# One 1 MB transfer per weight unit, and six output units in plain float32 instead of split float32r

### What does this kernel compute?

```python
qkv = silu(x @ qkv_w.T)                         # 32 heads of 128
scores = q k^T * decay;  y = scores v           # causal decay per head
z = sigmoid(x @ gate_w.T) * norm_w * rmsnorm(y)
x = layernorm(x + z @ out_w.T)
q, k, v = x @ Wq, ctx @ Wk, ctx @ Wv            # q and k rotated; 32 q heads, 8 kv heads
x = layernorm(x + softmax(mask(q k^T / sqrt(128))) v @ Wo)
x = layernorm(x + (silu(x @ wg.T * s) * (x @ wu.T * s)) @ wd.T * s)
```

### Which lines change?

Each unit is loaded in one transfer. Only the first four are cut: units 0 and 1 in four chunks, units 2 and 3 in two, each with a semaphore of its own, and TensorE waits for each chunk of units 0 and 1. The set of whole units gains the last self output unit and the cross output units 0, 1, 2, 3 and 7. For these ScalarE makes no w_hi, VectorE no w_lo and no low part of the activations; for the cross units ScalarE copies the heads to yx_full, and for the self unit TensorE reads y itself. The rest of the diff is the counting of semaphores that follows from it, and a path for whole feed-forward units (w_cast) that no unit takes.

```diff
-WHOLE = {UNIT["q", 0], UNIT["k", 0]}
+WHOLE = {UNIT[name] for name in (("q", 0), ("k", 0), ("out", GROUPS - 1), ("outx", 0), ("outx", 1), ("outx", 2),
+                                   ("outx", 3), ("outx", GROUPS - 1))}
 SPLIT = [n for n in range(len(UNITS)) if n not in WHOLE]
+PIECES = {0: [slice(k, k + 1) for k in range(KC)], 1: [slice(k, k + 1) for k in range(KC)],
+          2: [slice(0, 2), slice(2, 4)], 3: [slice(0, 2), slice(2, 4)]}
+def is_whole(name):
+    return UNIT[name] in WHOLE
...
+    yx_full = [sb(f"yx_full{n}", [P, GROUP, SEQ], over="decay_sb", skip=2 * n) for n in range(OUT_LAG - 1)]
...
-    def wait_loaded(eng, n, h):
-        eng.wait_ge(raw_in[n % RING][h], 16 * (n // RING + 1))
+    def wait_loaded(eng, n, k):
+        if n in PIECES:
+            j = [rows.start <= k < rows.stop for rows in PIECES[n]].index(True)
+            eng.wait_ge(piece_in[n][j], 16)
+        else:
+            eng.wait_ge(raw_in[n % RING], 16 * (n // RING + (n % RING not in PIECES)))
...
-                for h, rows in enumerate(halves(n)):
-                    if n >= RING and h == 0:
-                        sp.wait_ge(unit_used, n - RING + 1)
+                if n >= RING:
+                    sp.wait_ge(unit_used, n - RING + 1)
+                for j, rows in enumerate(PIECES.get(n, [slice(0, unit_shape(n)[0])])):
...
-                    sp.dma_start(dst, src).then_inc(raw_in[n % RING][h], 16)
+                    sp.dma_start(dst, src).then_inc(piece_in[n][j] if n in PIECES else raw_in[n % RING], 16)
...
             def z_hi(g):
                 wait_out_of_turn(act, ("z", g))
+                if is_whole(("out", g)):
+                    return
...
+                if is_whole(("outx", i)):
+                    nc.scalar.activation(yx_full[i % len(yx_hi)][:, :, :], heads_of(y_ps), ACT.Copy)\
+                        .then_inc(yx_full_done, 1)
+                    return
...
             def z_lo(g):
-                dve.wait_ge(y_hi_done, g + 1)
+                if is_whole(("out", g)):
+                    return
...
             def yx_lo_of(i):
-                dve.wait_ge(y_hi_done, GROUPS + i + 1)
+                if is_whole(("outx", i)):
+                    return
...
+                    if n in PIECES and n in WHOLE:
+                        wait_loaded(pe, n, rows.start + m)
                     ins = nc.tensor.matmul(bank, left, right, start=(first and m == 0),
                                            stop=(last and m == len(high + low) - 1))
...
-                y_parts = (None, hi[g % len(hi)], lo[g % len(lo)])
+                y_parts = (yx_full[g % len(yx_full)] if cross else y, hi[g % len(hi)], lo[g % len(lo)])
```

More of the change, by code:

```diff
@@ L106, with splits_before, wholes_before @@
 FFN_START = UNIT["f_gate", 0]
-WHOLE = {UNIT["q", 0], UNIT["k", 0]}
+WHOLE = {UNIT[name] for name in (("q", 0), ("k", 0), ("out", GROUPS - 1), ("outx", 0), ("outx", 1), ("outx", 2),
+                                   ("outx", 3), ("outx", GROUPS - 1))}
 SPLIT = [n for n in range(len(UNITS)) if n not in WHOLE]
+COPIED = [n for n in range(len(UNITS)) if n not in WHOLE or n >= FFN_START]
+PIECES = {0: [slice(k, k + 1) for k in range(KC)], 1: [slice(k, k + 1) for k in range(KC)],
+          2: [slice(0, 2), slice(2, 4)], 3: [slice(0, 2), slice(2, 4)]}
+def is_whole(name):
+    return UNIT[name] in WHOLE
+def splits_before(kind, g):
+    return sum(not is_whole((kind, i)) for i in range(g))
+def wholes_before(kind, g):
+    return g - splits_before(kind, g)
+OUT_SPLITS = splits_before("out", GROUPS)
 LO_STEPS = [UNIT[name] for name in (("v", 1), ("gate", 1), ("v", 6), ("gate", 6), ("kx", 0), ("kx", 0))]
@@ L156, in build @@
     w_hi = sb("w_hi", [P, RING, KC * DIM], FP32R)
+    w_cast = sb("w_cast", [P, RING, KC * DIM], over="w_hi")
     x_raw = sb("x_raw", [P, KC, SEQ])
@@ L235, in build @@
     consts_in, table_in, norm_w_in, scales_in = (sem(n) for n in ("consts_in", "table_in", "norm_w_in", "scales_in"))
-    raw_in = [[sem(f"raw_in{s}_{h}") for h in range(2)] for s in range(RING)]
+    raw_in = [sem(f"raw_in{s}") for s in range(RING)]
+    piece_in = {n: [sem(f"piece_in{n}_{j}") for j in range(len(PIECES[n]))] for n in PIECES}
     stored = sem("stored")
@@ L257, in build @@
     y_lo_done = sem("y_lo_done")
+    yx_full_done = sem("yx_full_done")
     onehot_done = sem("onehot_done")
@@ L366, in hi_of @@
             def hi_of(n, h):
-                if n in WHOLE:
+                if n not in COPIED:
                     return
-                wait_loaded(act, n, h)
                 rows = halves(n)[h]
+                wait_loaded(act, n, rows.start)
                 src = slot_rows(raw, n, rows)
                 src = src.bitcast(INT32) if n >= FFN_START else src
-                nc.scalar.activation(slot_rows(w_hi, n, rows), src, ACT.Copy).then_inc(hi_done, 1)
+                dst = slot_rows(w_cast if n in WHOLE else w_hi, n, rows)
+                nc.scalar.activation(dst, src, ACT.Copy).then_inc(hi_done, 1)
             next_half = [0]
@@ L606, in lo_of @@
                     return
-                dve.wait_ge(hi_done, 2 * SPLIT.index(n) + h + 1)
+                dve.wait_ge(hi_done, 2 * COPIED.index(n) + h + 1)
                 rows = halves(n)[h]
@@ L640, in scale_z @@
                 wait_turned(dve, ("z", g))
-                if g >= 1:
-                    dve.wait_ge(y_lo_done, g)
+                if g >= 1 and is_whole(("out", g - 1)):
+                    wait_used(dve, ("out", g - 1))
+                elif g >= 1:
+                    dve.wait_ge(y_lo_done, splits_before("out", g))
                 heads = slice(g * GROUP, (g + 1) * GROUP)
@@ L649, in z_lo @@
             def z_lo(g):
-                dve.wait_ge(y_hi_done, g + 1)
+                if is_whole(("out", g)):
+                    return
+                dve.wait_ge(y_hi_done, splits_before("out", g) + 1)
                 nc.vector.tensor_tensor(y_lo[g % 2][:, :, :], y[:, :, :], y_hi[g % 2][:, :, :].bitcast(FP32),
@@ L823, in yx_lo_of @@
             def yx_lo_of(i):
-                dve.wait_ge(y_hi_done, GROUPS + i + 1)
+                if is_whole(("outx", i)):
+                    return
+                dve.wait_ge(y_hi_done, OUT_SPLITS + splits_before("outx", i) + 1)
                 n = i % len(yx_hi)
@@ L904, in wait_unit @@
             def wait_unit(n, h):
-                if n in WHOLE:
-                    wait_loaded(pe, n, h)
+                if n in WHOLE and n >= FFN_START:
+                    pe.wait_ge(hi_done, 2 * COPIED.index(n) + h + 1)
+                elif n in WHOLE:
+                    wait_loaded(pe, n, halves(n)[h].start)
                 else:
@@ L920, in products @@
                     some = slice(0, rows_of(k))
-                    hi, lo, full = (slot_rows(t, n, rows)[some, k - rows.start, :] for t in (w_hi, w_lo, raw))
+                    whole = w_cast if n >= FFN_START else raw
+                    hi, lo, full = (slot_rows(t, n, rows)[some, k - rows.start, :] for t in (w_hi, w_lo, whole))
                     if n in WHOLE:
@@ L956, in output @@
                 n, g = UNIT[name], name[1]
-                pe.wait_ge(y_lo_done, g + 1 + (GROUPS if name[0] == "outx" else 0))
-                hi, lo = (yx_hi, yx_lo) if name[0] == "outx" else (y_hi, y_lo)
-                y_parts = (None, hi[g % len(hi)], lo[g % len(lo)])
+                cross = name[0] == "outx"
+                if not is_whole(name):
+                    pe.wait_ge(y_lo_done, (OUT_SPLITS if cross else 0) + splits_before(name[0], g) + 1)
+                elif cross:
+                    pe.wait_ge(yx_full_done, wholes_before("outx", g) + 1)
+                else:
+                    wait_out_of_turn(pe, ("z", g))
+                hi, lo = (yx_hi, yx_lo) if cross else (y_hi, y_lo)
+                y_parts = (yx_full[g % len(yx_full)] if cross else y, hi[g % len(hi)], lo[g % len(lo)])
                 for h in (0, 1) if half is None else (half,):
@@ L1086, in cross_times_v @@
                     wait_out_of_bank(pe, ("vx", i // GROUP))
-                pe.wait_ge(gated, GROUPS) if i == 0 else pe.wait_ge(y_lo_done, GROUPS + i)
+                if i == 0:
+                    pe.wait_ge(gated, GROUPS)
+                elif is_whole(("outx", i - 1)):
+                    pe.wait_ge(yx_full_done, wholes_before("outx", i))
+                else:
+                    pe.wait_ge(y_lo_done, OUT_SPLITS + splits_before("outx", i))
                 nc.tensor.matmul(y_ps[:, :], vx[:, i, :], p_t[:, :, :], start=True, stop=True).then_inc(y_done, 1)
```

### Where does the old version spend its time?

How to read it: one execution, slowest core, us unless ns; L and a number is a source line. 1 busy time by engine, 2 the same in 40 slices (tenths; PEclk the granted TensorE clock), 3 DMA queues, 4 the chain that set the end, 5 groups by cost and what they waited for, 6 DMA issues and landing times.

```text
span 293.9 us, 3601 instructions; the slowest of 8 cores (285.4 to 293.9 us)
## 1 busy us (share of the span) xinstructions
PE 261.2 (89%) x1234; PEld 204.8 (70%) x1234; DVE 239.2 (81%) x308; ACT 210.2 (72%) x352; POOL 0.4 (0%) x5
## 2 busy tenths in 40 slices
PE   5886998995899999999999986989599999999991
PEld 3354777784788888888888864667477676658981
DVE  2038687983978989889997999999999999769944
ACT  6747786865786969879896979276777675849730
POOL 0000000000000000000000000000000000000000
PEclk9799999999599999999999999899779999999998
DMA  6999999999999999999999999265447777374000
GB/s 114 309 261 328 321 292 353 339 275 321 294 287 340 308 321 319 298 357 289 337 362 305 272 336 308 110 224 207 143 144 224 233 259 219 119 228 170 2 0 36
DMA packets 21329, 73.19 MB, mean 249 GB/s; under 512 B 2624, under 2 KB 3008, under 8 KB 21312
## 3 DMA queue, kind: packets, MB, share of 16 engines
q1 hardware_dynamic: 21312, 72.97, 78.7%
HBM read 72.70 MB, written 0.26 MB: 248 GB/s over the span
## 4 chain that ended last, share of the span: by engine, by line
PE 44%; DVE 28%; DMA 14%; SPq 6%; issue 5%; ACT 1%; DVEq 0%
PE proj L930 26%; DMA raw<-weights 14%; DVE w_lo L611 14%; PE acc L930 10%; PE turned_ps L974 4%; SPq L331 4%; DVE sined L767 2%; DVE cosed L764 2%; DVE pb L811 2%; DVE neg_max L813 2%; PE y_ps L1008 2%; PE scores_ps L996 2%; SPq L344 1%; DVE yx_lo L827 1%; DVE rotated L774 1%
## 5 line engine op out<-in xcount | busy, mean ns | idle before, releaser
L611 DVE TENSOR_TENSOR w_lo<-raw,w_hi 128x1024 fp32r<-128x1024 f32 (+2 forms) x134 | 155.4, 1205 | 20.2 <-ACT w_hi L374 20.1
L374 ACT ACTIVATE w_hi<-raw 128x1024 fp32r<-128x1024 f32 (+2 forms) x134 | 134.1, 1040 | 20.0 <-DMA raw<-weights 19.9
L930 PE MATMUL proj<-w_hi,x_hi 128*128 128x512 f32 (+1 forms) x176 | 75.7, 430 | 3.5 <-DVE w_lo L611 3.2
L930 PE MATMUL proj<-w_lo,x_hi 128*128 128x512 f32 (+1 forms) x176 | 69.4, 394 | 0.0
L930 PE MATMUL proj<-w_hi,x_lo 128*128 128x512 f32 (+1 forms) x176 | 54.8, 393 | 0.0
L930 PEld LDWEIGHTS proj<-w_hi,x_hi 128*128 128x128 f32 x176 | 33.9, 193 | 11.9 <-issue 4.9
L930 PEld LDWEIGHTS proj<-w_hi,x_lo 128*128 128x128 f32 x176 | 33.5, 191 | 7.4
L930 PEld LDWEIGHTS proj<-w_lo,x_hi 128*128 128x128 f32 x176 | 33.9, 193 | 6.8 <-issue 1.5
L517 ACT ACTIVATE pb<-pb,neg_max 128x128 f32<-128x128 f32 x32 | 12.5, 391 | 16.2 <-DVE neg_max L813 16.2
L930 PE MATMUL acc<-w_hi,yx_hi 128*128 128x512 f32 x32 | 15.1, 473 | 0.0
L930 PE MATMUL acc<-w_hi,y_hi 128*128 128x512 f32 x32 | 13.1, 409 | 0.0
(11 more groups left out here) (128 smaller groups left out, 348.0 us busy)
## 6 DMA issues: line engine op xcount, KB each, us to landing
raw<-weights SPq DMA_DIRECT2D x120, 512.0 KB, 11.2
raw<-ffn_weights SPq DMA_DIRECT2D x13, 512.0 KB, 4.7
raw<-ffn_weights SPq DMA_DIRECT2D x4, 352.0 KB, 4.0
x_raw<-x_t SPq DMA_DIRECT2D x1, 256.0 KB, 3.5
table<-rope_table SPq DMA_DIRECT2D x1, 256.0 KB, 20.6
ctx_raw<-ctx_t SPq DMA_DIRECT2D x1, 256.0 KB, 14.2
x_res<-x_rows SPq DMA_DIRECT2D x1, 256.0 KB, 10.8
raw<-ffn_weights SPq DMA_DIRECT2D x1, 256.0 KB, 3.9
```

The costliest lines, as they stand in the source:

```text
L374: nc.scalar.activation(slot_rows(w_hi, n, rows), src, ACT.Copy).then_inc(hi_done, 1)
L611: nc.vector.tensor_tensor(slot_rows(w_lo, n, rows), src, slot_rows(w_hi, n, rows).bitcast(FP32), ALU.subtract).then_inc(lo_done, 1)
L930: ins = nc.tensor.matmul(bank, left, right, start=(first and m == 0), stop=(last and m == len(high + low) - 1))
```

### What were the times without the change?

| | before |
|---|---|
| median of 3 runs | 294.44 us (294.24 to 295.83) |
| profiled execution | 295.69 us; span of the slowest core 293.9 us, of all cores 285.4 to 293.9 us |
| TensorE busy | 261.2 us (89%) |
| VectorE busy | 239.2 us (81%), of which w_lo 155.4 us in 134 pieces |
| ScalarE busy | 210.2 us (72%), of which w_hi 134.1 us in 134 pieces of 1040 ns |
| ScalarE's w_hi waiting for weights | 19.9 us, 22 times, longest 4.5 us |
| DMA | 73.19 MB, mean 249 GB/s; 21312 packets in the weights' queue |
| chain that ended last | TensorE 44%, VectorE 28%, DMA 14% |

### What did the forecast say?

VectorE was taken to bound cross attention before the change, TensorE after it. Gains of 6 (cross attention), 0.3 (last self unit) and 0.9 (chunks), less 0.7 us (tail), made 6.5 us: 288.0 us, range 283.5 to 291.5.

### What happened to the run time?

The edit saved 3.9% of the run time.

The changed kernel takes 283.21 us (median of 4 runs, 282.69 to 284.01), against 294.57 us before; the ratio is 0.9609 (0.9573 to 0.9646), 11.4 us less. In some executions, among them the profiled one of the experiment with contiguous halves, two or more cores ran at a lower clock; the times and ratios leave such executions out, and the rows of that profile are taken from its other six cores.

What follows compares the result with a forecast made beforehand.

Steps and rivals of the forecast that it cites:

- The single 1 MB transfers change little: Weight loading: with DMA share 0.98 from 70 to 95 us and unchanged bytes, single transfers would change little in the sum.
- Cross attention, where VectorE set the pace: Cross attention, 170 to 248 us: plain float32 units relieve VectorE until TensorE becomes the bound; a gain of 6 us.
- the tail: End of the kernel, where TensorE bounds: the last cross output unit was to cost 0.7 us.
- A plain float32 unit: Cross output unit on TensorE: four float32 matmuls of 0.86 us take 3.44 us, 0.67 us more than before.
- 11 us of idle TensorE: Cross attention: 3.76 us idle in 20, so about 11 us recoverable over the 60 us from 188 to 248.
- TensorE's new round: Cross attention: TensorE's round was to grow from 7.6 us to 8.2 us and become the bound.
- A deduction of over 2 us for waits that stay: Cross attention: waits remaining because a score needs a rotation and its copy first, subtracted before counting 6 us.
- The last self output unit: End of self attention: this unit stands between TensorE work without gaps, so it gives at most 0.3 us.
- The chunks of the first two units: Kernel start: chunks let TensorE finish one chunk behind the data instead of two, a gain of 0.9 us.
- The feared cost: ScalarE's weight waits: later first halves and both conversions could cost 11 us, giving about 299 us; slower had chance 0.05.

Runs made afterwards that it cites:

- the experiment with contiguous halves: The kernel before with only the attention weights' place in HBM changed, so that each 512 KB half is one contiguous block; ratio 0.9684.
- the single transfers alone: The kernel before with one 1 MB transfer for each unit from the fifth on, only the first two units whole; 288.08 us, ratio 0.9733.
- the whole units alone: The kernel before with six more whole units, every unit still in two transfers of 512 KB; 291.01 us, ratio 0.9829.

### Why was the prediction wrong?

The gain has two causes: the single transfers alone were worth 7.9 us and the whole units alone 5.1 us. The forecast had the second and put the first at nothing. The main cause of the gain beyond the forecast is the way in which a transfer reads HBM. Before, each 512 KB transfer took 4 KB out of every 8 KB; one transfer per unit reads 1 MB without gaps. In the first four groups of self attention the DMA sets the pace, and its rate from 5 to 80 us rose from 312 to 325 GB/s in the mean of the cores. With the single transfers alone the kernel took 288.1 us, a ratio of 0.9733. With the old 512 KB transfers, rows of 4 KB and 21312 packets, and only each half made contiguous in HBM, the ratio was 0.9684. So most of it needs neither fewer transfers nor longer rows.

The longer rows seem to add a smaller part. From the squares of the first group to those of the last, self attention took 125.7 us before and 126.2 with the whole units alone. It took 121.7 and 122.3 us in the two kernels whose transfers were contiguous with rows of 4 KB, one in 512 KB transfers and one in 1 MB, and 119.7 to 119.9 us in the three with rows of 8 KB. That is some 4 us for contiguity and 2 us for the rows, each from one execution per kernel, in the mean of the cores. The totals do not separate the two, because in the two kernels with 4 KB rows the first group also came over 2 us earlier.

- "The single 1 MB transfers change little": this step failed. It took a DMA share of 0.98 and unchanged bytes to mean an unchanged rate. The share says that the DMA engines had work, not how fast they did it. Self attention ended 4.7 us earlier in the mean of the cores (155.8 to 151.1 us) and 7.4 us earlier on the slowest, which counts for the metric.
- Part of that is the clock. On the slowest core of before, TensorE stood idle for 4.01 us at 70 us, and the products after it took 0.63 us instead of 0.39; one unit took 5.2 us instead of 2.77, some 2.5 us lost on top of the wait. The changed kernel was granted 1.00 from 70 to 95 us on its slowest core. From 92 us on the groups of that core followed each other every 16.9 us, so none of it was made up. A starved core can thus be slowed twice. A core can be late with little of that: with the whole units alone the latest core began the last squares at 159.8 us too, at a granted clock of 0.98 and 300 GB/s from 5 to 80 us. What the clock is worth over many executions stays open.
- Cross attention, where VectorE set the pace: right in mechanism, and near in size partly by luck. Predicted were 6 us there less 0.7 us in the tail, 5.3 us together; measured from the first layer norm to the second were 4.9 us (89.8 to 84.9 us), on every core, in the changed kernel and with the whole units alone. A plain float32 unit takes 3.44 us on TensorE, as forecast, and TensorE became the bound, without a gap from 209 to 227 us. But the 6 us started from 11 us of idle TensorE, 3.76 us in the 20 from 190 to 210 us carried over 60, and before the change TensorE was idle for only 6.5 of those 60 us (60 less 53.48 busy):

```profile
188.00:248.00 60.00, 53.48 (x259) 40.53 (x257) 58.83 (x79) 42.72 (x98) 0.00 (x0) 0.94 0.60 194
```

The first busy time of this row is TensorE's, the third VectorE's. The stretch from 190 to 210 us holds half an output unit, where a later round holds a whole one. For the same reason TensorE's new round was put at 8.2 us and measured 8.83. A deduction of over 2 us for waits that stay, for which no row was given, brought the sum back near the measured size. Of the gain, 3.3 us lie in the one round in which TensorE had waited longest (two successive products of the attention weights with v started 12.8 us apart there before, 9.4 after).

- The last self output unit: 0.3 us predicted; from the last squares to the first norm it went from 10.8 to 10.2 us, 0.6 us.
- The chunks of the first two units: predicted to give 0.9 us, they gave nothing. Without them group 0 came 1.2 us earlier in the mean of the cores, and the kernel took 283.0 us instead of 283.2, which the scatter of the runs covers. The first 256 KB chunk was used at 8.20 us on one core, against 8.07 us for the first 512 KB half before. With 2 KB rows 4 KB apart instead of 8 KB apart the same chunk was used at 5.03 us.
- The feared cost, ScalarE waiting longer for a whole unit and then converting both halves, is small: its waits for weights went from 19.9 us in 22 times to 24.5 us in 24 on the profiled cores. In the chain that ended last its conversions take 2.9 us in three pieces, where they took 2.1 us in two.

The sum had about 5.6 us for the output units, 0.9 us for the chunks and nothing for the transfers. Measured are 5.1 us for the whole units alone (ratio 0.9829) and 7.9 us for the transfers alone, 13.0 us together. Less the 1 us that the chunks cost in the mean of the cores that is 12.0 us, against the 11.4 us of the whole change.

Why reading 4 KB out of every 8 KB is slower stays open; no run looks inside HBM. The Trainium skill, DMA: Bandwidth & Descriptors, Latency and other measured facts, reports lower rates for copies between HBM tensors whose rows lie a large power of two apart (512 KiB and more), advises padding that distance or a contiguous layout, and names aliasing of HBM channels as an inference that is not verified. The trace agrees in direction, with rows only 8 KB apart: 312 against 321 GB/s, with the layout alone changed. No run here tests the aliasing.

### What carries over to other kernels?

Lay the weights in HBM so that each transfer reads one contiguous block over all 128 partitions; cutting a block into column halves or chunks was not free here, even with rows of 2 or 4 KB. A DMA share near 1 is a reason to ask for the rate, not a proof that it can't rise: compare GB/s by core in the stretch where TensorE waits. And sum the metric for the slowest core: a wait there may also cost the clock.

### What did the runs show of the hardware?

- The layout of the weights alone (each half contiguous, same rows, packets and order) was worth 3.2% of the kernel, and the first group came 2.5 us earlier (30.1 to 27.6 us).
- With contiguous transfers, rows of 4 KB took 121.7 and 122.3 us from the first group's squares to the last's (512 KB and 1 MB transfers), rows of 8 KB 119.7 to 119.9 us.
- Two transfers of 64 partitions each, contiguous in HBM with 8 KB rows, brought 241 to 286 GB/s over the cores at a DMA share of 1.01 to 1.02, where one transfer over 128 partitions brought 313 to 337; the kernel took 342.35 us.
- The eight cores were not served alike: before, 302 to 320 GB/s in the same window, and spans from 285.4 to 293.9 us, which comes from self attention alone, since cross attention is as long on every core.
